# Half of the tiles ahead of the convolution, the other half inside it

### What does this kernel compute?

```python
# x, ctx: (8, 256, 512); k: (32, 512); H = 32 groups of 8 rows
v = _layernorm(x)
vr, x1r, x2r = (t.reshape(8, 32, 8, 512) for t in (v, ctx, ctx))
kv = vr[:, :, :, None, :] * x2r[:, :, None, :, :]
y = causal_convolution(kv, k)              # written with FFTs of 1024
y = y + kv * skip                          # skip: one weight per row
out = jnp.einsum('bhijl,bhil->bhjl', y, x1r)
x = x + jnp.tanh(g_xattn[0]) * out.reshape(8, 256, 512)
# then: routed FFN, quantised attention over ctx, ternary FFN
```

### What was edited?

The two blocks become one. Ahead of stage 0 only the eight even tiles pass. The odd tiles are normalised and turned inside stages 2 to 9, one each, in PSUM banks of that stage ahead of its products. Their skip terms follow from stage 11 on, in every second stage: ScalarE normalises the tile anew, ctx is loaded anew, GpSimd multiplies, TensorE sums with a matrix that already holds the skip weight and the gate, ScalarE copies the sum out, and GpSimd multiplies and adds. VectorE no longer takes part in them; it keeps the moments of the odd tiles, in stages 0 to 3. The skip additions of even tiles 4 to 7 move into stages 1 to 4 on GpSimd. The first products are made in four chunks. The key and value weights are loaded at stage 28 in place of stages 4 to 16.

```diff
--- before.py
+++ after.py
@@ -32,6 +32,7 @@
 GROUP = 4
 C_BUFFERS = 8
 T_BUFFERS = 3
+ODD_BUFFERS = 4
...
@@ -137,6 +138,8 @@
...
     m.first_kv = d[:, 2048:4096]
+    m.odd_c = d[:, 0:ODD_BUFFERS * D].rearrange("p (u n) -> p u n", u=ODD_BUFFERS)
+    m.odd_xn, m.odd_skip = (d[:, at:at + 2 * D].rearrange("p (u n) -> p u n", u=2) for at in (2048, 3072))
...
@@ -286,240 +299,258 @@
...
+    def sync(sp):
+        def load_x(g):
+            sp.dma_start(m.x[:, tiles_of(g), :], x_dram[:, tiles_of(g), :]).then_inc(x_loaded[g], 16)
+        def load_c(t):
+            sp.dma_start(m.c_stage[:, t, :], c_dram[TILES[t]]).then_inc(c_loaded[t], 16)
+        sp.dma_start(m.k_rows, io["k_reversed"]).then_inc(k_loaded, 16)
+        sp.dma_start(m.ident[:], io["identity"]).then_inc(ident_loaded, 16)
+        load_x(0)
+        load_x(1)
+        for t in range(GROUP):
+            load_c(t)
+        sp.wait_ge(k_low_ready, 1)
+        for part, rows in enumerate(m.k_parts_of_rows):
+            sp.dma_start(io["k_parts"][part], rows.bitcast(F32)).then_inc(k_stored, 16)
+        for t in range(GROUP, EVEN):
+            load_c(t)
+        sp.wait_ge(k_stored, 32)
+        for g in range(2):
+            load_windows(sp, m, io, g)
+            load_turned_ctx(sp, m, io, g)
+        load_x(2)
+        load_windows(sp, m, io, 2)
+        for q in range(2):
+            odd_load(sp, q)
+        load_x(3)
+        for q in range(2, ODD_BUFFERS):
+            odd_load(sp, q)
+        for dst, src in smalls:
+            sp.dma_start(dst, src).then_inc(small_loaded, 16)
...
+    def vector(dve):
+        def skip_product(t):
...
+        for t in range(EVEN):
+            skip_product(t)
+            if t >= 2:
+                skip_gate(t - 2)
+        first_product(0)
+        first_product(1)
+        first_low(0)
+        first_product(2)
+        first_low(1)
+        first_product(3)
+        first_low(2)
+        skip_gate(EVEN - 2)
+        first_low(3)
+        skip_gate(EVEN - 1)
...
+    def gpsimd(pool):
+        pool.wait_ge(consts_ready, 2)
+        deviations(pool, 0)
+        deviations(pool, 1)
+        for t in range(GROUP):
+            skip_add(pool, t)
...
+    def tensor(pe):
...
+            nc.tensor.matmul(ps[:, SKIP_BANK + t % 2, :], m.same_group[:], m.skip_stage[:, t % GROUP, :],
+                             start=True, stop=True).then_inc(skip_sums, 1)
+        pe.wait_ge(ident_loaded, 16)
+        pe.wait_ge(consts_ready, 2)
+        for t in range(EVEN):
+            turn_x(t)
+            turn_c(t)
+            if t >= 2:
+                sum_skip(t - 2)
...
+        nc.scalar.copy(m.identb[:], m.ident[:]).then_inc(ident_copied, 1)
+        act.wait_ge(gates_loaded, 16 * len(gating))
+        nc.scalar.activation(m.gates[:], m.gates[:], ACT.Tanh).then_inc(gates_ready, 1)
+        nc.scalar.activation(m.odd_group[:], m.same_group[:], ACT.Copy, scale=m.skip_w[:, 1:2]).then_inc(gates_ready, 1)
+        act.wait_ge(gates_ready, 2)
+        nc.scalar.activation(m.odd_group[:], m.odd_group[:], ACT.Copy, scale=m.gates[:, 0:1]).then_inc(gates_ready, 1)
...
+        for t in range(EVEN):
+            if t + 2 < EVEN:
+                normalise_even(t + 2)
+            take(t, x_rows(t), vT, X_BANK)
+            take(t, c_rows(t), cT, C_BANK)
+        for n in range(NC):
+            chunk = slice(WIDE * n, WIDE * (n + 1))
+            act.wait_ge(first_ready, n + 1)
+            nc.scalar.copy(m.kv_high[:, 0, chunk], m.first_kv[:, chunk]).then_inc(first_high, 1)
...
@@ -534,35 +565,91 @@
...
+    ODD_TURNS = range(2, 2 + EVEN)
+    ODD_SUMS = range(11, 11 + 2 * EVEN, 2)
+    LAST_LOADS = ODD_SUMS[-1] + 3
...
-                if g % GROUP == 0 and g <= GROUP * NC:
-                    c = g // GROUP - 1
-                    sp.dma_start(m.w_kv[:, c, :], io["L1_xattn_Wkv"][c * P:(c + 1) * P, :]).then_inc(m.w_kv_loaded, 16)
                 load_turned_ctx(sp, m, io, g)
                 if g + 1 < NG:
                     sp.wait_ge(conv_done, g - 1)
                     load_windows(sp, m, io, g + 1)
+                if 3 <= g < 3 + EVEN:
+                    s.odd_load(sp, g + 1)
+                if g >= 14 and g % 2 == 0 and (g - 14) // 2 < EVEN - ODD_BUFFERS:
+                    s.odd_load(sp, EVEN + ODD_BUFFERS + (g - 14) // 2)
+                if g == LAST_LOADS:
+                    sp.wait_ge(s.skip_added, 2 * EVEN)
+                    for n in range(NC):
+                        sp.dma_start(m.w_kv[:, n, :], io["L1_xattn_Wkv"][n * P:(n + 1) * P, :]).then_inc(m.w_kv_loaded, 16)
...
+            def take_odd(n):
+                u = ODD_TURNS[n] % 2
+                for turned, rowsT, bank in ((s.x_rows(EVEN + n), vT, 2), (s.c_rows(EVEN + n), cT, 3)):
+                    act.wait_ge(s.rows_turned, turned)
+                    nc.scalar.copy(rowsT[:, :, TILES[EVEN + n], :],
+                                   m.psum[:, NC * u + bank, :].rearrange("p (c k) -> p c k", c=NC)).then_inc(s.rows_taken, 1)
...
+            def norm_to_turn(n):
...
+                s.normalise(act, TILES[EVEN + n], m.odd_xn[:, n % 2, :], s.xn_ready)
...
+            def norm_to_skip(n):
...
+                s.normalise(act, TILES[EVEN + n], m.odd_xn[:, n % 2, :], s.xn_ready)
+            def take_sums(n):
...
+                nc.scalar.copy(m.odd_skip[:, n % 2, :], m.psum[:, NC * (ODD_SUMS[n] % 2) + 3, :]).then_inc(s.odd_sums_taken, 1)
+            s.scalar(act)
             for g in range(1, NG):
                 u = g % 2
                 if g >= 2:
@@ -570,7 +657,15 @@
                     act.wait_ge(conv_done, g - 1)
                 act.wait_ge(products_ready, g)
-                nc.scalar.copy(m.kv_high[:, u, :], m.kv[:, u, :]).then_inc(kv_high, 1)
+                nc.scalar.copy(m.kv_high[:, u, :], m.kv[:, 1 - u, :]).then_inc(kv_high, 1)
+                if (n := index(ODD_TURNS, g - 1)) is not None:
+                    take_odd(n)
+                if (n := index(ODD_SUMS, g - 1)) is not None:
+                    take_sums(n)
+                if (n := index(ODD_TURNS, g)) is not None:
+                    norm_to_turn(n)
+                if (n := index(ODD_SUMS, g + 2)) is not None:
+                    norm_to_skip(n)
         @block.gpsimd
...
@@ -580,45 +675,107 @@
...
+            def odd_product(n):
+                q = EVEN + n
+                pool.wait_ge(s.xn_ready, EVEN + q + 1)
+                pool.wait_ge(s.odd_c_loaded[q % ODD_BUFFERS], 16 * (q // ODD_BUFFERS + 2))
+                nc.gpsimd.tensor_tensor(m.odd_xn[:, n % 2, :], m.odd_xn[:, n % 2, :], m.odd_c[:, q % ODD_BUFFERS, :], ALU.mult).then_inc(s.odd_products, 1)
+            def odd_gate(n):
+                row, skip = m.x[:, TILES[EVEN + n], :], m.odd_skip[:, n % 2, :]
+                pool.wait_ge(s.odd_sums_taken, n + 1)
+                nc.gpsimd.tensor_tensor(skip, skip, m.odd_c[:, (EVEN + n) % ODD_BUFFERS, :], ALU.mult).then_inc(s.odd_gated, 1)
+                pool.wait_ge(s.odd_gated, n + 1)
+                nc.gpsimd.tensor_tensor(row, row, skip, ALU.add).then_inc(s.skip_added, 1)
+            s.gpsimd(pool)
             form(1)
             form(2)
+            s.deviations(pool, 2)
             for g in range(1, NG):
                 split_last(g)
                 if g + 2 < NG:
                     form(g + 2)
-            for n, t in enumerate(m.last_tiles):
-                nc.gpsimd.tensor_tensor(m.x[:, t, :], m.x[:, t, :], m.skip_stage[:, n, :], ALU.add)
+                if g <= GROUP:
+                    s.skip_add(pool, GROUP + g - 1)
+                if g == GROUP + 1:
+                    s.deviations(pool, 3)
+                if (n := index(ODD_SUMS, g + 1)) is not None:
+                    odd_product(n)
+                if (n := index(ODD_SUMS, g - 2)) is not None:
+                    odd_gate(n)
...
+            def turn_odd(n, u):
+                loaded = s.odd_c_loaded[n % ODD_BUFFERS]
+                for bank, ready, number, rows in ((2, s.xn_ready, EVEN + n + 1, m.odd_xn[:, n % 2, :]),
+                                                  (3, loaded, 16 * (n // ODD_BUFFERS + 2), m.odd_c[:, n % ODD_BUFFERS, :])):
+                    pe.wait_ge(ready, number)
+                    for k in range(NC):
+                        last = nc.tensor.transpose(m.psum[:, NC * u + bank, k * P:(k + 1) * P], rows[:, k * P:(k + 1) * P], m.ident[:])
+                    last.then_inc(s.rows_turned, 1)
+            def sum_odd(n, u):
+                if n == 0:
+                    pe.wait_ge(s.gates_ready, 3)
+                pe.wait_ge(s.odd_products, n + 1)
+                nc.tensor.matmul(m.psum[:, NC * u + 3, :], m.odd_group[:], m.odd_xn[:, n % 2, :], start=True, stop=True).then_inc(s.skip_sums, 1)
+            s.tensor(pe)
             for g in range(NG):
                 u, w = g % 2, g % T_BUFFERS
...
+                turned, summed = index(ODD_TURNS, g), index(ODD_SUMS, g)
+                if turned is not None:
```

(207 more changed lines are left out.)

199 lines of the change are left out of this document (11 added, 188 removed).

### What did one profiled run look like?

The page is one execution under the profiler, slowest core; times in us unless marked ns, Lnnn a source line. Parts: engine busy times, 40 slices in busy tenths (PEclk is TensorE's granted clock), DMA queues, the critical chain, the costliest instruction groups (busy, mean ns, idle before and its releaser), DMA issues.

```text
span 611.7 us, 8675 instructions; the slowest of 8 cores (605.4 to 611.7 us)
## 1 busy us (share of the span) xinstructions
PE 551.9 (90%) x3297; PEld 378.2 (62%) x3297; DVE 527.6 (86%) x787; ACT 266.6 (44%) x308; POOL 261.8 (43%) x183
## 2 busy tenths in 40 slices
PE   0787699999999999997989999998999879888998
PEld 0553588888888888885558744354444445566675
DVE  2599699999999999998786489999798898999983
ACT  1665222322232223221652210125456568898891
POOL 0366886765766566643141000036758620300300
PEclk9898999999999999998899999998999879998999
DMA  5936036647563554340100600000000100000000
GB/s 154 308 97 150 6 80 142 138 93 141 104 125 86 95 118 88 87 95 20 66 1 4 188 0 1 1 1 2 0 1 0 70 1 2 1 3 1 2 19 18
DMA packets 24099, 38.38 MB, mean 63 GB/s; under 512 B 3605, under 2 KB 8469, under 8 KB 24058
## 3 DMA queue, kind: packets, MB, share of 16 engines
q1 hardware_dynamic: 24058, 37.83, 26.3%
HBM read 37.14 MB, written 0.69 MB: 62 GB/s over the span
## 4 chain that ended last, share of the span: by engine, by line
PE 29%; DVE 17%; issue 4%; ACT 1%; POOL 1%; DVEq 0%; ACTq 0%
PE psum L938 11%; DVE sb_work L1792 6%; PE psum L1641 2%; PE psum L996 2%; PE psum L1606 2%; PE psum L1595 2%; PE psum L965 2%; DVE sb_choice L1170 1%; PE psum L989 1%; DVE sb_x L1112 1%; PE psum L1624 1%; PE psum L1020 1%; DVE sb_work L1261 1%; PE psum L1693 1%; PE psum L1708 1%
## 5 line engine op out<-in xcount | busy, mean ns | idle before, releaser
L584 POOL TENSOR_TENSOR sb_region_c<-sb_region_a,sb_region_b 128x2048 f32<-128x2048 f32 x31 | 116.5, 3759 | 60.0 <-DVE sb_kv_low L645 53.4
L938 PE MATMUL psum<-sb_region_d,sb_region_b 128*128 128x512 f32 x256 | 126.5, 619 | 3.3 <-DVE sb_work L1261 3.3
L628 PE MATMUL psum<-sb_kv_high,sb_windows_high 128*128 128x512 f32 x320 | 124.7, 390 | 5.0 <-PEq L295 2.8
L573 ACT CAST sb_kv_high<-sb_region_c 128x2048 fp32r<-128x2048 f32 x31 | 59.2, 1909 | 154.1 <-PE psum L628 144.1
L628 PE MATMUL psum<-sb_kv_high,sb_windows_low 128*128 128x512 f32 x320 | 124.5, 389 | 0.0
L628 PE MATMUL psum<-sb_kv_low,sb_windows_high 128*128 128x512 f32 x320 | 124.5, 389 | 0.0
L1792 DVE TENSOR_SCALAR_CACHE_REDUCE sb_work<-psum,sb_small 128x1024 f32<-128x1024 f32 x64 | 79.7, 1277 | 1.9 <-PE psum L1595 1.5
L645 DVE TENSOR_TENSOR sb_kv_low<-sb_region_c,sb_kv_high 128x1792 fp32r<-128x1792 f32 x31 | 73.4, 2367 | 6.0 <-ACT sb_kv_high L573 6.0
L670 DVE TENSOR_TENSOR sb_region_c<-psum,sb_turned_ctx 128x2048 f32<-128x2048 f32 x31 | 71.0, 2292 | 2.7
L628 PEld LDWEIGHTS psum<-sb_kv_high,sb_windows_high 128*128 128x128 f32 x320 | 60.1, 188 | 18.4 <-issue 6.2
L938 PEld LDWEIGHTS psum<-sb_region_d,sb_region_b 128*128 128x128 f32 x256 | 45.2, 195 | 41.1 <-issue 37.3
(11 more groups left out here) (255 smaller groups left out, 841.3 us busy)
## 6 DMA issues: line engine op xcount, KB each, us to landing
sb_windows_high<-k_parts SPq DMA_DIRECT2D x32, 256.0 KB, 4.1
sb_windows_low<-k_parts SPq DMA_DIRECT2D x32, 256.0 KB, 4.5
sb_x<-x SPq DMA_DIRECT2D x4, 1024.0 KB, 12.4
sb_region_c<-ctx SPq DMA_DIRECT2D x16, 256.0 KB, 7.4
sb_turned_ctx<-ctx_turned SPq DMA_DIRECT2D x32, 128.0 KB, 2.1
sb_region_d<-L_xattn_Wkv SPq DMA_DIRECT2D x4, 512.0 KB, 4.1
sb_keys<-L_ffn_weight SPq DMA_DIRECT2D x1, 1024.0 KB, 5.9
sb_x<-L_ffn_expert_w SPq DMA_DIRECT2D x1, 1024.0 KB
```

The lines of the kernel that those rows point to most:

```text
L573: nc.scalar.copy(m.kv_high[:, u, :], m.kv[:, u, :]).then_inc(kv_high, 1)
L584: nc.gpsimd.tensor_tensor(four(m.kv[:, g % 2, :]), v[:, :, g, :].unsqueeze(2).to_broadcast(shape), c[:, :, g, :].unsqueeze(3).to_broadcast ...
L628: last = nc.tensor.matmul(m.psum[:, NC * u + lc, :], weights, rows[:, u, chunk], start=(mc == 0 and n == 0), stop=(mc == lc and n == len(p ...
L938: last = nc.tensor.matmul(out[:, u, :], cT[:, c, t, :], m.w_kv[:, c, column:column + D], start=(c == 0), stop=(c == NC - 1 and n < NT))
```

### How fast was the old version?

| What | Value |
|---|---|
| measured, median | 616.79 us |
| profiled execution, span of its slowest core | 611.7 us |
| first block, until the first product of stage 0 | 0 to 63.7 us |
| TensorE's first product of stage 1 | 73.0 us |
| VectorE busy, 30 to 40 and 40 to 50 us | 9.36 and 9.35 of 10 us |
| TensorE busy, 80 to 280 us | 10.00 of every 10 us |
| VectorE busy, 120 to 160 us | 39.46 of 40 us |
| GpSimd busy, 120 to 160 us | 26.31 of 40 us |
| granted TensorE clock, 80 to 280 us | 1.00 |
| VectorE L645 (split, 1792 columns), at 90.8 and 97.3 us | 2.01 us |
| VectorE L670 and L675 (gate, reduce) | 2292 and 2274 ns |
| GpSimd L584 (form) and L591 (its part of the split), mean | 3759 and 854 ns |
| GpSimd 128x512 operation, L421 in the first block | 1.25 to 1.8 us |
| VectorE's work for four tiles in the first block (L343 to L367) | 9.8 us (29.36 to 39.16) |

### What was expected?

VectorE was to bound the part ahead of stage 0, TensorE the convolution, and from stage 11 VectorE's split and GpSimd, excluding each other. Sum: 616.8 - 23 + 7 + 1 + about 15 = 617 us, range 603 to 627.

### Did it help?

The kernel now needs 0.96% more time.

The changed kernel is slower by 1.0%: the ratio to the kernel before is 1.0096, with a 95% interval of 1.0064 to 1.0127, some 6 us on 615.8 us. In all runs together the medians are 638.94 us after and 615.8 us before, but the first holds runs in which some cores ran at a lower granted clock, so this text compares undisturbed runs, and cores at an undisturbed clock (620.14 and 622.61 us are such runs of the changed kernel). The profiled execution, the slower of these two, has a span of 620.8 us, against 611.7 before; the median of its eight cores is 617.4 us against 608.2.

What follows compares the result with a forecast made beforehand.

Steps and rivals of the forecast that it cites:

- the likeliest case: Whole kernel: 617 us, from 616.8 us before; chance of a change within 2% put at 0.70.
- The start: Ahead of stage 1: eight fewer tiles and an earlier second load of x start it about 23 us earlier, near 50 us.
- A pair of stages: From stage 11 on: GpSimd and VectorE's split together need about 16.5 us per two stages, where 13.6 were taken before.
- this collision: Stages from 11 on: VectorE's split and GpSimd exclude each other, costing about 19 us, between 10 and 21; about 15 summed.
- That rival: Skip-term stages: TensorE stays the pace, sums cost 7 us, kernel near 607 us; faster by over 2% had chance 0.16.
- The turns: In the convolution: turning eight odd tiles on TensorE adds 7 us; VectorE's moments in stages 0 and 1 add about 1.
- The rest: After the convolution: nothing changes, as the late load of the weights has some 20 us to land in.

### Why was the prediction right, and where a term was off?

**The main cause.** The change buys about 22 to 26 us at the start and pays more than that back inside the convolution, most of it because VectorE's split (the subtraction that forms `kv_low`), which reads two inputs from SBUF, and GpSimd's operations exclude each other. The 19 stages from gate 11 to gate 30, which hold seven of the eight sums for the odd tiles' skip terms (a gate is VectorE's product of a stage's result with ctx), went from 129.2 to 149.6 us. With GpSimd's three operations for each odd tile cut to 8 columns they fell to 135.8 us; with all of GpSimd's work kept but the split reading one input from PSUM, so that it no longer forms the low part, they fell to 136.1 us, and the median span from 617.4 to 597.5 us. With 24 such GpSimd operations added to the kernel before, and nothing else, they rose from 129.2 to 151.4 us.

**The place and the size of the answer held.** 617 us with a range of 603 to 627 was forecast, as no change over 2%. Measured is a ratio of 1.0096, which on 615.8 us is 621.7 us: inside the range, 5 us over the likeliest case.

**The start.** The forecast put the start of stage 1 near 50 us in place of 73.0, 23 us earlier. On the slowest core of the changed kernel it began at 47.5 us, 25.5 us earlier; by gate 0 the gain was 22.4 us on core 4 and 23.3 in the median of the eight. Only one GpSimd form fell before the first products, not two; the second fell into stage 0 and took 5.50 us in place of 3.71.

**A pair of stages.** The forecast read the exclusion from one split that took 4.21 us in place of 2.01 beside a form (by its rows the two overlap for 2.34 us, not 2.2), and added up all that must go one after the other in two stages: 6.5 us a stage and 3.5 us of new GpSimd operations. This sum, 13.0 + 3.5 = 16.5 us, was measured as 16.54 us. The Trainium skill, on the page "SBUF — State Buffer", section "Who interferes with whom", says that "A DVE instruction with two SBUF inputs contends with a GpSimd instruction that reads SBUF" (DVE is VectorE), and calls the ports that they share "an exclusive lock". By that rule a split with a PSUM input should be free, and the trace agrees: 2.01 us beside a GpSimd operation, against 3.07 and 4.48 us with two inputs in SBUF.

**The term that was too small.** The prediction reckoned about 19 us for this collision and then used about 15 in its sum, with 7 us as the price if TensorE kept the pace instead. That rival had no share: with TensorE's sums cut to 8 columns the stretch took 150.3 us, no less than before the cut. Measured are 20.4 us from gate 11 to gate 30; with that figure in the sum the likeliest case would have been near 622 us. The forecast's own premises, seven pairs at 2.9 us after a first one, make 20.3. That this comes so close is in part luck: GpSimd ran ahead for two pairs, which took 14.5 us each, six pairs took 16.5 to 16.6 us in place of 13.6, and the last three stages took 0.8 us more than before.

**The turns.** The eight turns and the moments were put at 7 + 1 us. From gate 0 to gate 11, with one sum in the stretch, 10.2 us were lost on core 4, 11.0 in the median of the eight and 13.7 on the slowest core. Without the collision (the split reading PSUM) it was 7.5 us on core 4. So the prediction was right on TensorE's share and left the collision out of these stages: 2.7 us on core 4. The four skip additions that moved into stages 1 to 4 are GpSimd operations of the kind that collides (two of them took 3.07 and 3.08 us in place of 1.30 there), but how the 2.7 us divide between them, the forms and the moments no run shows. On the slowest core TensorE also waited 1.91 us before the turns at 97.4 us, for something that the profile does not name.

**The rest.** That nothing changes after the convolution was right: from gate 30 to the end the slowest core needed 334.3 us before and 334.2 us after, though the key and value weights are loaded only at stage 28.

### What carries over to other kernels?

Where VectorE reads two inputs from SBUF while GpSimd works, add the durations of both to one budget, and compare it with the period of the stage: here 6.5 of 6.8 us were already used (3.76 + 0.74 us of GpSimd and 2.01 us of the split), which neither engine's busy share (39.46 and 26.31 of 40 us) tells as such. Work moved off a busy VectorE onto an idle-looking GpSimd is not free then: the 3.5 us of GpSimd in a pair of stages lengthened it by 2.9 us. What a shorter first part brings must be set against the slack of the stages that take its work, engine by engine.

### What did the runs show of the hardware?

One input from SBUF does not free every operation of VectorE. The split ran free with one input in PSUM, but an operation with a single small input was held up. In stage 3 the sum of four variances and the epsilon, 4 columns wide, took 2.71 us beside a GpSimd form, against 0.17 us elsewhere (timelines of VectorE and GpSimd, slowest core of the changed kernel):

```profile
14.31 0.17 DVE L364 TENSOR_SCALAR sb_var_eps<-sb_mean_var 128x4 f32<-128x4 f32 x1
...
81.43 2.71 DVE L364 TENSOR_SCALAR sb_var_eps<-sb_mean_var 128x4 f32<-128x4 f32 x1
84.05 0.16 DVE L365 TENSOR_SCALAR sb_shift<-sb_mean_var 128x4 f32<-128x4 f32 x1
...
80.31 3.80 POOL L687 TENSOR_TENSOR sb_region_c<-sb_region_a,sb_region_b 128x2048 f32<-128x2048 f32 x1
```

GpSimd's form ran there from 80.31 to 84.11 us. The normalisation of the next odd tiles waits for this result, and gate 4 came 10.7 us after gate 3, on all eight cores. With the split reading PSUM the same operation took 0.79 us on core 4, again until a form ended beside it, and gate 4 came 8.1 us after gate 3. No run isolates its share.

The granted clock stood at its lower level after some of TensorE's waits and not after others. Busy time by window, slowest core of the changed kernel (window, its length, then PE, its weight loads, DVE, ACT and POOL, then the granted clock, the DMA share and GB/s):

```profile
37.80:44.00 6.20, 6.20 (x15) 4.81 (x16) 6.20 (x9) 3.04 (x3) 1.97 (x1) 0.51 0.55 174
44.00:54.00 10.00, 10.00 (x46) 8.28 (x45) 9.88 (x12) 2.63 (x2) 9.60 (x6) 1.00 0.23 47
192.00:194.00 2.00, 2.00 (x6) 1.47 (x5) 2.00 (x2) 0.59 (x1) 2.00 (x1) 0.50 0.00 0
194.00:198.00 4.00, 4.00 (x19) 3.30 (x18) 4.00 (x2) 0.00 (x0) 3.92 (x3) 1.00 0.56 76
```

It stood at 0.50, the 1.2 GHz level, after TensorE had waited 1.85 us for GpSimd's product, and at 0.51 in the first six microseconds of stage 0, after idle stretches of 0.80, 3.12 and 0.88 us. At that level a product was issued every 0.43 us in place of 0.23. In stage 0, 14 of them went at the lower level, about 2.8 us.

That is not all a cost of the change. In the kernel before, at the start of stage 0, the clock stood at the lower level on seven of the eight cores, and on the slowest at 1.00, after the same wait of 2.75 us. Cores 4 and 7 of that kernel:

```profile
64.00:66.00 2.00, 2.00 (x6) 1.54 (x5) 0.00 (x0) 0.00 (x0) 2.00 (x1) 0.50 0.00 0
...
64.00:66.00 2.00, 2.00 (x10) 1.64 (x9) 0.00 (x0) 0.00 (x0) 2.00 (x1) 1.00 0.00 0
```

On core 4 seven products went at that level there, about 1.4 us. The prediction counted neither. Inside the convolution the lower level cost nothing that shows: from gate 11 to gate 30 the slowest core, which had it at 192 us, took 149.70 us, and core 4, which stood at 1.00 throughout, 149.64 us.
